# Gate weights spread by DMA, weighting on GpSimd, and fp16 high/low products for the second expert matmul

## The edit

The gate weights, transposed, are stored to DRAM by one transfer per half and loaded back by ten, each expert's row repeated over 64 partitions (`cw_spread`). The selection product and its tables go. GpSimd multiplies silu by them. The hidden values go to a float16 high part (ScalarE) and a low part (GpSimd and VectorE in turn), the second weights are split likewise on GpSimd, and each second product becomes three float16 products; the very last block stays float32 and is weighted on VectorE. Six buffers in place of four, the second products five blocks behind in place of four, and the transposes of the gate weights at earlier steps.

```diff
-LAG_Y = 4
+LAG_Y = 5
-BY = dict(spread=4, weightsT0=7, ..., weightsT=17,
+BY = dict(spread=4, weightsT0=1, ..., weightsT=13,
-GATE_ALSO = {9: 3, 10: 2, 11: 1, 12: 1, 13: 1, 14: 2}
+GATE_ALSO = {9: 3, 10: 2, 11: 2, 12: 2}
-NA13 = 4
+NA13 = 6
+CHUNKS = (0, 1, 4, 8, 12, 16)
...
+        def low_on_pool(m):
+            return m % 2 == 1
...
             for n in range(HALVES):                                   # SyncE
+                sp.wait_ge(s_cwb, n + 1)
+                sp.dma_start(cw_store[n, :, :], cwT[CW_HI:CW_ROWS, half(n)]).then_inc(s_cws, 16)
+                sp.wait_ge(s_cws, 16 * (n + 1))
+                if n == 0:
+                    sp.wait_ge(s_pv, HALVES + 1)
+                for q, (first, end) in enumerate(zip(CHUNKS, CHUNKS[1:])):
+                    if n:
+                        sp.wait_ge(s_cwl[q], 32 * n)
+                    for e in range(2):
+                        src = bass.AP(cw_store.tensor, (n * EXPERTS + 2 * first + e) * HN,
+                                      [[0, INTER], [2 * HN, end - first], [1, HN]])
+                        sp.dma_start(cw_spread[e * INTER:(e + 1) * INTER, n * BLOCKS + first:n * BLOCKS + end, :],
+                                     src).then_inc(s_cwl[q], 16)
...
+            for piece in range(PIECES):                               # GpSimd
+                at = slice(piece * NB // PIECES, (piece + 1) * NB // PIECES)
+                pool.tensor_copy(w2_hi[:, at, :], w2_sb[:, at, :]).then_inc(s_pool, 1)
+                pool.wait_ge(s_pool, 2 * PIECES + piece + 1)
+                last = pool.tensor_tensor(out=w2_lo[:, at, :], in0=w2_sb[:, at, :], in1=w2_hi[:, at, :],
+                                          op=ALU.subtract)
+            def low_hidden(m):
+                pool.wait_ge(s_hh, m + 1)
+                pool.tensor_tensor(out=h_hl[:, buffer(m), 1, :], in0=act1[:, buffer(m), :],
+                                   in1=h_hl[:, buffer(m), 0, :], op=ALU.subtract).then_inc(s_lp, 1)
+            def weight_silu(m):
+                pool.wait_ge(s_silu, m + 1)
+                pool.wait_ge(s_cwl[chunk_of(k)], 32 * (n + 1))
+                pool.tensor_tensor(out=at, in0=at, in1=cw_spread[:, n * BLOCKS + k - 1, :], op=ALU.mult) \
+                    .then_inc(s_g, 1)
+            for m in range(HALVES * NB):
+                if block_of(m)[1] and m != LAST:
+                    weight_silu(m)
...
+                if m >= 2 and low_on_pool(m - 2):
+                    low_hidden(m - 2)
...
             def hidden(m):                                            # VectorE
-                    V.scalar_tensor_tensor(act1[:, a, :], C[n % 2][:, 0:HN], 1.0 / CW_SCALE, act1[:, a, :], ALU.mult,
-                                           ALU.mult).then_inc(s_g, 1)
...
-                V.scalar_tensor_tensor(h_sb[:, a, :], A13[a][:, HN:], bias, act1[:, a, :], ALU.add, ALU.mult) \
+                V.scalar_tensor_tensor(act1[:, a, :], A13[a][:, HN:], bias, act1[:, a, :], ALU.add, ALU.mult) \
                     .then_inc(s_h, 1)
+            def low_hidden(m):
+                dve.wait_ge(s_hh, m + 1)
+                V.tensor_tensor(h_hl[:, buffer(m), 1, :], act1[:, buffer(m), :], h_hl[:, buffer(m), 0, :],
+                                ALU.subtract).then_inc(s_lv, 1)
...
             def silu(m):                                              # ScalarE
-                    act.wait_ge(s_h, last + 1)
+                    act.wait_ge(s_lp if low_on_pool(last) else s_lv, lows(last))
+            def high_hidden(m):
+                act.wait_ge(s_h, m + 1)
+                if last_in(m) is not None:
+                    act.wait_ge(s_y, last_in(m) + 1)
+                A.activation(h_hl[:, buffer(m), 0, :], act1[:, buffer(m), :], ACT.Copy).then_inc(s_hh, 1)
             for m in range(HALVES * NB):
                 silu(m)
+                if m >= 2:
+                    high_hidden(m - 2)
...
             def expert_out(m):                                        # TensorE
-                    done = M(YE[n][:, at], h_sb[:, buffer(m), at], w2_sb[:, k, :], start=False,
+                    hi, lo = (h_hl[:, buffer(m), part, at] for part in range(2))
+                    M(YE[n][:, at], hi, w2_hi[:, k, :], start=False, stop=False, skip_group_check=True)
+                    M(YE[n][:, at], hi, w2_lo[:, k, :], start=False, stop=False, skip_group_check=True)
+                    done = M(YE[n][:, at], lo, w2_hi[:, k, :], start=False,
                              stop=last and t == HT - 1, skip_group_check=True)
-            def expert_weights(m):
-                M(C[spread_blocks(m) % 2][:, 0:HN], bc_sel[:, 2 * k - 2:2 * k, :].rearrange("p e f -> p (e f)"),
-                  cwT_hl[:, half(n)], start=True, stop=True).then_inc(s_c, 1)
```

More of the change, by code:

```diff
@@ L64 @@
 MIX = (16, 8, 16, 8)
+LAST = HALVES * NB - 1
 BURST = 4
-LAG_Y = 4
+LAG_Y = 5
 AT = dict(rows=(2, 10, 22, 25), rows_out=(2, 11, 23, 26), late=14, late_out=15, values=17, values_out=18,
@@ L72 @@
           logits=56, logit_max=57, gate_exp=58, gate=59)
-BY = dict(spread=4, weightsT0=7, divide=1, project=2, norms=2, rstd1=3, rstd2=5, normedT=8, normedT_out=8, low=8,
-          logits=9, logit_max=8, gate_exp=9, gate=9, weightsT=17,
+BY = dict(spread=4, weightsT0=1, divide=1, project=2, norms=2, rstd1=3, rstd2=5, normedT=8, normedT_out=8, low=8,
+          logits=9, logit_max=8, gate_exp=9, gate=9, weightsT=13,
           output=20, rstd3=22)
 NORM_STEPS = {2: 4, 3: 2, 4: 2, 5: 2}
-GATE_ALSO = {9: 3, 10: 2, 11: 1, 12: 1, 13: 1, 14: 2}
+GATE_ALSO = {9: 3, 10: 2, 11: 2, 12: 2}
 GATE_STEPS = {t: 1 for t in range(59, TILES + LAG)}
@@ L140, in program @@
         eye8 = sb("eye8", [P, DK])
-        eye32 = sb("eye32", [P, EXPERTS])
         spread = sb("spread", [P, P], F16)
-        bc_sel = sb("bc_sel", [P, EXPERTS, INTER], F16)
         ident_half = sb("ident_half", [P, P], F16)
@@ L172, in program @@
         w2_sb = sb("w2_sb", [P, NB, DIM])
+        w2_hl = w13[:, :, :].rearrange("p k m -> p (k m)").bitcast(F16).rearrange("p (s k d) -> p s k d", s=2, d=DIM)
+        w2_hi, w2_lo = w2_hl[:, 0, :, :], w2_hl[:, 1, :, :]
         x_in = sb("x_in", [P, NT, DIM])
@@ L208, in program @@
         cwx = sb("cwx", [P, HT, 3, EXPERTS])
-        cwT_hl = sb("cwT_hl", [P, SEQ], F16)
         cwT = sb("cwT", [P, SEQ])
@@ L212, in program @@
         h_sb = sb("h_sb", [P, NA13, HN])
+        h_hl = h_sb[:, :, :].rearrange("p a n -> p (a n)").bitcast(F16).rearrange("p (a k n) -> p a k n", k=2, n=HN)
         y_tok = xn
@@ L217, in program @@
         q_split = act1[:, 2:4, :].rearrange("p a n -> p (a n)").bitcast(F16).rearrange("p (k n) -> p k n", k=2)
-        k_split = h_sb[:, :, :].rearrange("p a n -> p (a n)").bitcast(F16) \
+        k_split = h_sb[:, 0:4, :].rearrange("p a n -> p (a n)").bitcast(F16) \
             .rearrange("p (s k n) -> p s k n", s=2, k=2)
+        cw_spread = probsT[:, 0, :, :].rearrange("p a b -> p (a b)").rearrange("p (k n) -> p k n", n=HN)
         scratch = probsT[:, 1, :, :].rearrange("p a b -> p (a b)")
@@ L237, in program @@
         XT_B = [S[3], Y]
-        A13, C, CW, YE = [S[1], S[2], S[0], O], [T[0], S[3]], [S[3], Y], [T[1], O]
+        A13, CW, YE = [S[1], S[2], S[0], T[0], S[3], O], [S[3], Y], [T[1], O]
         CW_HI, CW_ROWS = 2 * EXPERTS, 3 * EXPERTS
@@ L296, in program @@
         s_lateT = sem("late_weightsT")
-        s_eye = sem("expert_rows_folded")
         s_sel = sem("expert_selections_ready")
@@ L325, in program @@
         s_cwp = sem("gate_weightsT_in_psum")
-        s_cwt = sem("gate_weightsT_ready")
-        s_cwh = sem("gate_weightsT_high")
-        s_cwb = sem("gate_weightsT_for_biases")
+        s_cwb = sem("gate_weightsT_ready")
+        s_cws = sem("gate_weightsT_stored")
+        s_cwl = [sem(f"gate_weights_spread{q}") for q in range(len(CHUNKS) - 1)]
         s_w13 = sem("expert_weights_split")
@@ L331, in program @@
         s_ab = sem("expert_inputs_ready")
-        s_c = sem("expert_weights_spread")
         s_silu = sem("silu_ready")
@@ L335, in program @@
         s_h = sem("hidden_ready")
+        s_hh = sem("hidden_high")
+        s_lv = sem("hidden_low_by_vector")
+        s_lp = sem("hidden_low_by_gpsimd")
+        s_w2p = sem("last_weights_split")
         s_y = sem("experts_summed")
@@ L338, in program @@
         s_stored = sem("out_stored")
-        N_MASK = 18
+        N_MASK = 17
         N_TABLES = 9
@@ L346, in program, with weighted, chunk_of @@
         split_store = nc.dram_tensor("splits_dram", [2, P, 2, SEQ], F16, kind="Internal").ap()
+        cw_store = nc.dram_tensor("gate_weights_dram", [HALVES, EXPERTS, HN], F32, kind="Internal").ap()
         out_v = out.rearrange("b (t p) d -> p (b t) d", p=P)
-        def spread_blocks(m):
+        def weighted(m):
             return m - m // NB
+        def chunk_of(k):
+            return max(q for q in range(len(CHUNKS) - 1) if CHUNKS[q] < k)
         def block_of(m):
@@ L364, in last_in, with lows @@
```

(79 more changed lines are left out.)

## The program it belongs to

```python
weights, indices = _gate(xf, gw, gb)          # softmax, best 4 of 8 groups, then best 4 of 32 experts
cw = jnp.zeros((T, E), xf.dtype).at[jnp.arange(T)[:, None], indices].add(weights)

def body(y, p):                               # once for each of the 32 experts (128 -> 64 -> 128)
    w1e, b1e, w3e, b3e, w2e, b2e, we = p
    h = jax.nn.silu(xf @ w1e + b1e) * (xf @ w3e + b3e)
    return (y + we[:, None] * (h @ w2e + b2e), None)
y, _ = jax.lax.scan(body, y0, (w1, b1, w3, b3, w2, b2, cw.T))
z = jax.nn.silu(xf @ sw1 + sb1) * (xf @ sw3 + sb3) @ sw2 + sb2
return (y + z).reshape(shape)
```

## The kernel as it stood

| what | us |
|---|---|
| profiled execution (8 cores) | 155.87 |
| span of its slowest core | 154.1 |
| TensorE busy | 144.0 |
| VectorE busy | 117.5 |
| ScalarE busy | 97.1 |
| GpSimd busy | 63.9 |
| silu, 128x256 (line 1038) | 0.475 each |
| product with the other branch, 128x256 (line 843) | 0.484 each |
| weighting by VectorE, 128x256 (line 837) | about 0.42 each |
| first weighting by VectorE starts | 106.36 |
| last second product of a block starts | 149.1 |

### One profiled run, no edit

How to read it: one execution, slowest core, us unless ns; L and a number is a source line. 1 busy time by engine, 2 the same in 40 slices (tenths; PEclk the granted TensorE clock), 3 DMA queues, 4 the chain that set the end, 5 groups by cost and what they waited for, 6 DMA issues and landing times.

```text
span 154.1 us, 4542 instructions; the slowest of 8 cores (152.8 to 154.1 us)
## 1 busy us (share of the span) xinstructions
PE 144.0 (93%) x1762; PEld 112.6 (73%) x1762; DVE 117.5 (76%) x318; ACT 97.1 (63%) x242; POOL 63.9 (41%) x88
## 2 busy tenths in 40 slices
PE   5999899999999999999998999899999999999970
PEld 4866366676577877878765776678989798999960
DVE  2777999697975877775899779717998797787663
ACT  3338699777667877855989899715449545343310
POOL 6288579799999995499011000020110000010001
PEclk9999999999999999999999999999999999999999
DMA  3011123004689007500000000000000000001001
GB/s 96 9 10 50 55 83 89 13 0 141 155 183 277 5 4 176 117 0 4 2 0 4 0 4 2 4 4 0 0 4 0 2 0 6 0 0 38 0 0 34
DMA packets 7039, 6.07 MB, mean 39 GB/s; under 512 B 739, under 2 KB 6378, under 8 KB 7018
## 3 DMA queue, kind: packets, MB, share of 16 engines
q1 hardware_dynamic: 6640, 5.64, 14.5%
q10 hardware_dynamic: 378, 0.14, 0.4%
HBM read 5.01 MB, written 0.77 MB: 38 GB/s over the span
## 4 chain that ended last, share of the span: by engine, by line
PE 56%; issue 15%; ACT 12%; DVE 11%; POOL 4%; POOLq 1%; DVEq 0%; ACTq 0%
PE T L1080 10%; PE O L1241 8%; ACT probs L991 8%; PE S L1214 6%; PE S L1205 5%; DVE neg_max L726 4%; PE T L1318 4%; PE S L1288 3%; PE S L1289 2%; PE S L1290 2%; POOL qp L510 2%; PE T L1096 2%; PE Y L1173 1%; DVE probsT L733 1%; PE Y L1089 1%
## 5 line engine op out<-in xcount | busy, mean ns | idle before, releaser
L726 DVE TENSOR_REDUCE neg_max<-S 128x1 f32<-128x512 f32 x64 | 41.1, 685 | 12.4 <-PE S L1214 11.9
L991 ACT ACTIVATE probs<-S,neg_max 128x512 f32<-128x512 f32 x64 | 43.5, 691 | 2.8 <-DVE neg_max L726 2.7
L1080 PE MATMUL T<-ident,probs 128*128 128x128 f32 x256 | 33.7, 273 | 0.9 <-ACT probsT L999 0.6
L1080 PEld LDWEIGHTS T<-ident,probs 128*128 128x128 f32 x256 | 28.6, 141 | 2.2 <-issue 0.9
L999 ACT ACTIVATE probsT<-T 128x512 f32<-128x512 f32 x35 | 20.8, 600 | 14.0 <-PE T L1080 13.6
L481 POOL TENSOR_TENSOR stats<-stats,mhalf 128x2 f32<-128x2 f32 (+1 forms) x7 | 5.2, 746 | 57.3 <-DVE stats L615 57.3
L1038 ACT ACTIVATE act<-S,late_cols 128x256 f32<-128x256 f32 x30 | 14.2, 475 | 18.4 <-PE S L1290 17.4
L1205 PE MATMUL S<-k_stack,qc 96*32 96x512 f16 (+11 forms) x320 | 20.2, 340 | 1.0 <-ACT k_stack L982 0.4
L733 DVE COPY probsT<-T 128x512 f32<-128x512 f32 x29 | 19.8, 682 | 1.0 <-PE T L1080 1.0
L1214 PE MATMUL S<-toep,qp 128*128 128x264 f16 (+23 forms) x128 | 18.5, 267 | 0.0
L843 DVE SCALAR_TENSOR_TENSOR h_sb<-S,late_cols,act 128x256 f32<-128x256 f32 x30 | 14.5, 484 | 5.2 <-PE O L1318 3.8
(11 more groups left out here) (209 smaller groups left out, 220.6 us busy)
## 6 DMA issues: line engine op xcount, KB each, us to landing
toep<-embedding_lines_dram SPq DMA_DIRECT2D x2, 192.0 KB
k_stack<-splits_dram SPq DMA_DIRECT2D x3, 128.0 KB, 2.5
q_stack<-splits_dram SPq DMA_DIRECT2D x3, 96.0 KB, 2.2
x_in<-in_L_attn_x SPq DMA_DIRECT2D x1, 256.0 KB, 3.4
splits_dram<-h_sb SPq DMA_DIRECT2D x1, 256.0 KB, 2.1
out_dram<-xn SPq DMA_DIRECT2D x2, 128.0 KB, 1.8
splits_dram<-act SPq DMA_DIRECT2D x1, 192.0 KB, 2.5
w<-in_L_ffn_sw SPq DMA_DIRECT2D x2, 64.0 KB, 3.0
```

The lines of the kernel that those rows point to most:

```text
L726: V.tensor_reduce(neg_max[:, t:t + 1], S[t % NS][:, :], AX, ALU.max, negate=True).then_inc(s_m, 1)
L991: A.activation(probs[:, t % NE, :], S[t % NS][:, :], ACT.Exp, bias=neg_max[:, t:t + 1], accum_out=sums[:, t:t + 1]).then_inc(s_e, 1)
L1080: last = pe.transpose(bank[:, t * P:(t + 1) * P], src[:, t, :], ident[:, :])
```

## Measured

Slower: a run takes 8.4% more time than it did.

The changed kernel takes 168.63 us (median of 4 runs, 168.18 to 169.23), the kernel before 155.45 us (median of 4). The ratio is 1.0844, with a 95% interval of 1.0817 to 1.0871: 13 us slower, where 153.0 us and a gain had been forecast.

A forecast was written before the change was run, and what follows sets the result against it. TensorE was taken to set the pace, GpSimd just under it; TensorE's 2 to 7 us gain, partly given back to late second-half gate weights, put the last product near 147 instead of 149.5 us: 153.0 us, range 149.5 to 157.5.

The forecast's parts named there:

- TensorE's gain: Expert stage: a block costs TensorE 1.0 to 1.15 us instead of 1.22 us, 2 to 7 us less over 34 blocks.
- when the second half's weights are ready: Second half's gate weights: ready about 123 us instead of 126.1 us; with 5 us of transfers, block 18 weighted near 128 us.
- the last product: End of the expert stage: last product ends near 147 us instead of 149.5 us.
- The way through memory: Gate weights' store and load: about 2.5 us each, by the load of the key stack.
- the weighting of block 1: Start of the expert stage: first weighting near 107 us, about 1 us later than before.
- GpSimd's pace: Expert stage: 1.5 steps of 0.67 us, about 1.0 us a block plus waits, a second limit just under TensorE's.
- The 23 steps from block 18 on: Second half on GpSimd: 23 steps of 0.67 us take 15.4 us, then a tail of about 3 us.
- The strongest rival that had been named: GpSimd's steps stretch to 0.9 us beside busy VectorE, block 1.35 us, kernel 158 us; slower by over 0.5%: chance 0.21.

## Looking back

### Why the prediction was wrong

**The main cause.** The gate of the second half ends too late (131.74 us, against 126.10 us before the change), TensorE stands at the transposes of its weights, and so block 18, the first routed block of that half, comes 11.5 us later. There are two reasons, which nearly add up. A run that left out the way of the gate weights through memory, with a resident tile in their place, and had the transposes of the second half back at block 17 (and the gate's steps spread as before the change) took 160.37 us, 8.3 us less than the changed kernel's 168.63 us. A run that only put the second products back in float32 took 162.15 us, 6.5 us less. Both together took 154.93 us, 0.9965 of the kernel before. So transfers with their placement cost 8.3 us (7.2 us when the other part is already out), the split into high and low parts 6.5 us (5.4 us), and what is left of the change, weighting on GpSimd with no selection products and six buffers, is worth about half a microsecond: block 18 still comes 1.6 us later than before the change (130.33 against 128.73 us), but from there to the end it takes 22.5 us instead of 25.4 us. Between two runs without the transfers that differ only in the split, 3.2 us lie ahead of block 18 (weighted at 133.51 against 130.33 us) and 3.0 us behind it (25.5 against 22.5 us).

**TensorE's gain was forecast about rightly.** Six float16 products were put at 0.35 to 0.5 us and took 0.34 us; a block costs TensorE 0.99 us at full clock in place of 1.22 us, where 1.0 to 1.15 us had been forecast. None of it reached the end: before block 18 TensorE stood waiting, and from 141 to 158.7 us the chain of waits runs mainly through GpSimd's steps.

**The step that failed: when the second half's weights are ready.** They were forecast at 123 us, since the transposes had been moved up from block 17 to 13, with block 18 weighted near 128 us; no wait was put on VectorE's gate itself. Measured: the last step of the gate started at 131.31 us, against 125.68 us before, and block 18 was weighted at 140.21 us against 128.73 us before. An earlier place in the order of an engine does not make its input earlier. TensorE came to the transposes 5.8 us ahead of the gate and stood there, and blocks 14 to 17 stood behind them. The granted clock fell to 0.50 (1.2 GHz), and the next three blocks came 1.92 us apart. Of the 13.9 us by which the last product ended later than forecast (160.9 against 147 us), 12.2 us are block 18's later start and 1.7 us the longer way from there. Of the 12.2 us, 8.7 us are the gate's later end (131.74 against 123 us) and 3.5 us the way from there to block 18 (8.5 us in place of 5 us), where GpSimd waited for the blocks of the half-clock stretch and not for the loads: both of its waits for loads (7.6 us in all) lie in the first half. With the transposes back at block 17 and the gate's steps spread as before, the kernel took 170.51 us, because GpSimd then waited 5.7 us for the loads. The way through memory, put at two times 2.5 us, was undersized as well: from the store to the first weighting it took 6.2 us in the first half (100.97 to 107.21 us), and 8.7 us to the weighting of block 2.

**Why the gate was later, though nothing in it was changed.** It runs on VectorE in order between the hidden products, and these now wait for more. The exponentials that it starts from came 4.2 us later than before (122.53 against 118.30 us), VectorE took it up 2.8 us after them instead of 0.03 us, and 1.4 us were regained, as its steps stand closer together (5.99 us from the first to the last in place of 7.35 us). First, it waits for the transfers: the weighting of block 1 started at 107.21 us, as forecast, but that of block 2 at 109.63 us, because the second chunk landed then; without the transfers the gate ended 3.1 us earlier. Second, for the high part from ScalarE, which stands behind ScalarE's two table loads of 1.28 us each around the gate's exponential: VectorE waited 2.67 us and took up the gate at 125.32 us. The kernel before had these table loads too, but its gate did not stand behind them on VectorE. With float32 products it began 0.03 us after the exponentials again. Third, GpSimd held up VectorE's steps that read two operands from SBUF: the gate's first two took 0.71 and 0.70 us against 0.19 and 0.18 us before, while the products with the other branch, one operand of which is in PSUM, stayed at 0.48 us. The page "SBUF — State Buffer" of the Trainium skill, section "SBUF: two separate sides", states that VectorE with two inputs in SBUF and GpSimd take one shared port pair in turn, and that the loser blocks for the whole instruction. By that rule a short step waits out a long one; the trace agrees: the gate's first three steps end at 126.03, 126.65 and 127.32 us, each 0.04 or 0.05 us after a step of GpSimd (125.98, 126.61 and 127.28 us). With the weighting on VectorE the first step was back at 0.18 us, and the kernel took 166.67 us, a gain of 2.0 us. Read from the trace this is the smallest of the three for the gate: the gate's first three steps took 1.5 us more than before (125.32 to 127.25 us against 118.33 to 118.76 us).

**GpSimd's pace was undersized.** A step was put at 0.67 us, from a subtraction of that size. The subtraction did cost that (0.67 us undisturbed), but the weighting cost 0.72 us alone and 0.80 us in the mean, so two blocks took 2.24 us on GpSimd (two weightings and a subtraction, then again, from 148.35 to 152.83 us) and a block 1.12 us, slower than TensorE's 0.99 us. The 23 steps from block 18 on, put at 15.4 us, took 18.5 us (140.21 to 158.73 us), with a step of the layer norm and some waits among them. That took away the rest of the gain in the second half: from block 18 to the end it took 25.6 us, against 25.4 us before; with only the second products back in float32 it took 22.4 us, as TensorE's 1.10 us a block and a shorter tail then ruled. The strongest rival that had been named, a stretch of GpSimd's steps to 0.9 us and 158 us in all, came near the size of some steps (0.80 us in the mean, up to 0.98 us), but it was not the main cause: 11.5 of the 11.7 us by which the span grew came about before block 18.

**What stays open.** How the split's 5.4 to 6.5 us would divide if VectorE took up the gate before the low part was not tried. Nor was the price of the half clock taken apart from that of the waits ahead of it. The runs without transfers used a resident tile in place of the gate weights, so no run shows a schedule in which spread weights arrive in time.

### What to carry to other kernels

When a broadcast through TensorE is replaced by a store and a load, count from the instruction that makes the data, not from the place of the transposes in the program: here the way from the transposes to the first weighting was 1.9 us before (126.87 to 128.73 us) and 7.3 us through memory with the transposes at the same block (133.32 to 140.59 us), and there was no such spare time ahead of the first use. Ask, for each engine that works in order, what a new wait in it puts behind it: here a copy on ScalarE put the gate on VectorE behind two table loads, and a transposition that had been moved up parked TensorE. A faster product is worth nothing while the stage waits for another chain, and an engine taken up as helper needs its own price per step with its neighbour running.

### What the runs showed of the hardware

- Loads from DRAM that repeat each row over 64 partitions: SyncE took 0.47 to 1.0 us to issue each of the ten transfers of a half, and transfers of 256 KB landed after 6.6 us in the median; the engines moved 249 to 251 GB/s from 110 to 114 us. GpSimd could start on the second chunk (transfers of 192 KB) 2.4 us after the first (transfers of 64 KB).
- Six float16 products of 128 columns with 128 by 128 weights, each with its own weight load, followed one another every 0.06 us at full clock; the same at half clock every 0.11 us.
- A small VectorE step (128x32, float32, two operands in SBUF) took 0.19 us beside an idle GpSimd and 0.71 us beside a weighting; in turn GpSimd's weighting went from 0.72 us to as much as 0.98 us.
